# Opening of a two-layer decoder kernel: constants in two loads, weights issued earlier, keys' signs later, dequantisation in two waits

## What was changed

The table of constants is reordered, so that those needed first (identity, ones, epsilons, rounding constants, the exponent of minus a half, cut from 64 columns to 8) stand in front: 269 columns of 128 rows. ScalarE's queue loads these alone; the rest is loaded by SyncE's queue behind the first sublayer's projection weights and counts into their semaphore, whose waits go from 48 to 64. SyncE issues the qkv weights and bias ahead of the taps. VectorE casts two constants instead of four; ScalarE casts the other two (causal, before) later, behind the signs of the projection weights. ScalarE signals the signs of the qkv weights at once, copies the first transposed rows, and takes the keys' signs (a regrouped copy) after that; TensorE waits for them only ahead of the matmuls that use them. The projection signals once after its first 512 columns and once after the last, and VectorE's dequantisation, which has two instructions of 512 columns, waits for each.

```diff
--- before.py
+++ after.py
@@ -62,9 +62,9 @@
 EXT = DS + DS // 2
 
 
-CONSTS = {"ident": 128, "ones": 128, "before": 128, "iota": 128, "causal": 64, "cos": 128,
-          "sin": 128, "minus_half": 64, "ln_eps": 1, "minus_one": 1,
-          "edges": 8, "lower": 64, "first_slot": 8, "round": 1, "unround": 1, "rms_eps": 1,
+CONSTS = {"ident": 128, "ones": 128, "minus_half": 8, "ln_eps": 1, "minus_one": 1, "round": 1, "unround": 1, "rms_eps": 1,
+          "before": 128, "iota": 128, "causal": 64, "cos": 128, "sin": 128,
+          "edges": 8, "lower": 64, "first_slot": 8,
           "token": 1, "code": 16, "unused": NT}
 CONST_AT = {}
 _at = 0
@@ -72,6 +72,7 @@
     CONST_AT[_name] = (_at, _at + _width)
     _at += _width
 NCONST = _at
+FIRST_CONSTS = CONST_AT["before"][0]
 
 
 def build(nc, a):
@@ -460,10 +461,10 @@
         @block.sync
         def _(sp):
             sp.dma_start(X[:, 0:2, :], a["x"][0:2, :, :].rearrange("b t c -> t b c")).then_inc(x_in[0], 16)
+            sp.dma_start(qkv_w, a["qkv_w"]).then_inc(qkv_in, 16)
+            sp.dma_start(qkv_b, rows("qkv_b", 3 * C)).then_inc(qkv_b_in, 16)
             sp.dma_start(taps, a["taps"]).then_inc(taps_in, 16)
             sp.dma_start(skip, a["d_skip"].rearrange("(h o) -> h o", o=1)).then_inc(taps_in, 16)
-            sp.dma_start(qkv_w, a["qkv_w"]).then_inc(qkv_in, 16)
-            sp.dma_start(qkv_b, rows("qkv_b", 3 * C)).then_inc(qkv_b_in, 16)
             sp.dma_start(X[:, 2:B, :], a["x"][2:B, :, :].rearrange("b t c -> t b c")).then_inc(x_in[1], 16)
 
             def toeplitz(h):
@@ -476,7 +477,8 @@
             sp.wait_ge(taps_stored, 16)
             toeplitz(0)
             toeplitz(1)
-            for dst, src in ((proj_w, a["proj_w"]), (proj_b, rows("proj_b", C)), (norm_w, rows("norm_w", C))):
+            for dst, src in ((proj_w, a["proj_w"]), (proj_b, rows("proj_b", C)), (norm_w, rows("norm_w", C)),
+                             (const[:, FIRST_CONSTS:], a["const"][:, FIRST_CONSTS:])):
                 sp.dma_start(dst, src).then_inc(w0_in, 16)
             for h in range(2, HS):
                 toeplitz(h)
@@ -597,7 +599,7 @@
                     pool.wait_ge(S["A_qk"], 2 * (t + 1) + 2)
                     conv_heads((2 * t + 2, 2 * t + 3))
                 if 0 <= t < B:
-                    pool.wait_ge(w0_in, 48)
+                    pool.wait_ge(w0_in, 64)
                     pool.wait_ge(S["A_xq"], t + 1)
                     add_proj_bias(slice(t, t + 1))
                 if 0 <= t - 3 < B - 1:
@@ -746,9 +748,7 @@
                 dve.wait_ge(normed, nth(j, p, before=B * s))
 
             dve.wait_ge(const_in, 16)
-            dve.tensor_copy(ident_bf[:, :], ident)
-            dve.tensor_copy(causal_bf[:, :], cst("causal")).then_inc(bf_made, 1)
-            dve.tensor_copy(before_bf[:, :], cst("before"))
+            dve.tensor_copy(ident_bf[:, :], ident).then_inc(bf_made, 1)
             dve.tensor_copy(ones_bf[:, :], ones)
             def x_scales(n, bs):
                 dve.wait_ge(x_in[n], 16)
@@ -780,7 +780,7 @@
 
             def projection_abs():
 
-                dve.wait_ge(w0_in, 48)
+                dve.wait_ge(w0_in, 64)
                 dve.tensor_reduce(wsc[:, 1:2], proj_w, AX.XY, ALU.add, apply_absolute_value=True).then_inc(w_abs, 1)
 
             def projection_scale():
@@ -790,9 +790,10 @@
                 dve.drain()
 
             def dequantise(b):
-                dve.wait_ge(S["A_qkv"], b + 1)
+                dve.wait_ge(S["A_qkv"], 2 * b + 1)
                 dve.scalar_tensor_tensor(qkv_of(b)[:, 0:2 * C], qkv_ps[:, 0:2 * C], x_step[:, b:b + 1],
                                          qkv_b[:, 0:2 * C], ALU.mult, ALU.add)
+                dve.wait_ge(S["A_qkv"], 2 * b + 2)
                 if b == 0:
                     dve.wait_ge(S["A_k_bias"], 1)
                 dve.scalar_tensor_tensor(qkv_of(b)[:, 2 * C:4 * C], qkv_ps[:, 2 * C:4 * C], x_step[:, b:b + 1],
@@ -1381,7 +1382,7 @@
             def copy(dst, src):
                 return act.activation(dst, src, ACT.Copy)
 
-            act.dma_start(const[:, :], a["const"]).then_inc(const_in, 16)
+            act.dma_start(const[:, 0:FIRST_CONSTS], a["const"][:, 0:FIRST_CONSTS]).then_inc(const_in, 16)
             act.sem_inc(conv_out, 2)
             act.sem_inc(normed, 2)
 
@@ -1435,12 +1436,12 @@
                     .then_inc(S["A_xq2T_sb"], 1)
 
             act.wait_ge(qkv_in, 16)
-            act.activation(qkv_sign, qkv_w, ACT.Sign)
+            act.activation(qkv_sign, qkv_w, ACT.Sign).then_inc(w_signed, 1)
+            copy_xqT(0)
             for k in range(KC):
                 last = act.activation(k_sign[:, k, :].rearrange("p (g d) -> p g d", g=H0),
                                       qkv_w[:, k, P:P + C].rearrange("p (d g) -> p g d", g=H0), ACT.Sign)
             last.then_inc(w_signed, 1)
-            copy_xqT(0)
             act.wait_ge(qkv_b_in, 16)
             copy(vk_b[:, C:2 * C].rearrange("p (g d) -> p g d", g=H0),
                  qkv_b[:, P:P + C].rearrange("p (d g) -> p g d", g=H0))
@@ -1448,8 +1449,10 @@
             copy_xqT(1)
             act.wait_ge(S["A_x_by"], 2)
             quantise_x(2)
-            act.wait_ge(w0_in, 48)
+            act.wait_ge(w0_in, 64)
             act.activation(proj_sign, proj_w, ACT.Sign).then_inc(w_signed, 1)
+            copy(causal_bf[:, :], cst("causal"))
+            copy(before_bf[:, :], cst("before")).then_inc(bf_made, 1)
 
             def extend_q(j, p):
                 x = bank(p, 0)[:, 0:C].rearrange("p (k h i) -> p k h i", k=KC, h=HS)
@@ -1691,10 +1694,13 @@
                 if b:
                     pe.wait_ge(S["A_deq"], b)
                 for lo, w in ((0, qkv_sign[:, :, 0:512]), (512, qkv_sign[:, :, 512:768]), (768, k_sign)):
+                    if b == 0 and lo == 768:
+                        pe.wait_ge(w_signed, 2)
                     for k in range(KC):
                         last = pe.matmul(qkv_ps[:, lo:lo + w.shape[2]], xqT[:, b, k, :], w[:, k, :],
                                          start=(k == 0), stop=(k == KC - 1))
-                last.then_inc(S["A_qkv"], 1)
+                    if lo != 512:
+                        last.then_inc(S["A_qkv"], 1)
 
             def score_sums(b):
 
@@ -1785,7 +1791,8 @@
                 if t == -1:
                     pe.wait_ge(w_abs, 2)
                     pe.matmul(PS[:, 4, 1:2], ones, wsc[:, 1:2], start=True, stop=True).then_inc(w_abs_sum, 1)
-                    pe.wait_ge(w_signed, 2)
+                    pe.wait_ge(w_signed, 3)
+                    pe.wait_ge(bf_made, 2)
                 if 0 <= t - 2 < B:
                     project(t - 2)
                 if 0 <= t + 1 < B:
```

## The computation

```python
def _bitlinear(x, w, b):
    w_scale = jnp.maximum(jnp.mean(jnp.abs(w)), 1e-05)
    w_q = sign(w)                      # straight-through form in the reference
    x_scale = jnp.maximum(jnp.max(jnp.abs(x), axis=-1, keepdims=True), 1e-05)
    x_q = round(x / x_scale * 127.0)
    return einsum('...i,oi->...o', x_q, w_q) * (x_scale * w_scale / 127.0) + b

qkv = _bitlinear(x, qkv_w, qkv_b)      # 256 -> 768, 16 heads of 16
attn = softmax(einsum('blhd,blgd->blhg', q, k) * scale)   # over heads, token by token
local = einsum('blhg,blgd->blhd', attn, v)
out = _bitlinear(_rmsnorm(local, norm_w), proj_w, proj_b)
x = layernorm(x + out)
```

## The kernel as it stood

| | |
|---|---|
| median of 3 runs | 652.02 us (651.77 to 652.04) |
| profiled execution's own time | 651.26 us |
| its span in the profile | 649.5 us |
| busy, share of the span | PE 87%, DVE 70%, POOL 48%, ACT 39% |
| VectorE busy, 0 to 16 us | 7.50 us of 16 |
| VectorE busy, 16 to 32 us | 14.85 us of 16 |
| VectorE busy, 32 to 250 us | 176.34 us of 218 |
| DMA, 0 to 16 us | 77% of the 16 engines' time, 273 GB/s |

### Its profile

One profiled execution on the slowest core, in us unless ns is written; L12 is line 12 of the kernel. 1 busy time (PEld: TensorE's weight loads), 2 busy tenths in 40 slices (PEclk: granted clock), 3 DMA queues, 4 the chain that ended last, 5 costly groups with the idle time before them and its releaser, 6 DMA issues.

```text
span 649.5 us, 11405 instructions
## 1 busy us (share of the span) xinstructions
PE 565.1 (87%) x4043; PEld 456.5 (70%) x4043; DVE 455.4 (70%) x982; ACT 251.2 (39%) x736; POOL 313.6 (48%) x387
## 2 busy tenths in 40 slices
PE   1799979885889899998789999999999889988782
PEld 0687758774788566665778898898898577766672
DVE  4999999999874732221777777776754468888846
ACT  3323323323323333332042532542443468676420
POOL 0135566676633077765376767767755122121201
PEclk9999989996879999999799999999999999999867
DMA  7200000253002233502100001400000000000001
GB/s 269 62 20 18 17 17 17 45 219 130 9 26 82 111 105 118 200 26 89 33 18 16 2 17 50 179 1 2 0 2 1 9 10 19 10 10 18 2 1 66
DMA packets 15177, 33.19 MB, mean 51 GB/s; under 512 B 2609, under 2 KB 11601, under 8 KB 14225
## 3 DMA queue, kind: packets, MB, share of 16 engines
q1 hardware_dynamic: 12768, 25.91, 11.9%
q0 software_dynamic: 2208, 6.03, 3.0%
q10 hardware_dynamic: 144, 0.52, 0.3%
HBM read 27.32 MB, written 5.14 MB: 50 GB/s over the span
## 4 chain that ended last, share of the span: by engine, by line
PE 37%; issue 26%; POOL 11%; DVE 11%; POOLq 8%; ACT 3%; DMA 2%; DVEq 2%; SPq 0%; ACTq 0%
PE PS L2044 7%; PE PS L2002 6%; PE PS L1912 4%; PE PS L2018 3%; POOL WK L306 3%; PE PS L1763 2%; POOLq L584 2%; POOL shift L571 2%; POOLq L589 2%; PE PS L1933 2%; POOL X L548 2%; PE PS L2028 1%; ACT WK L1575 1%; PE PS L1931 1%; PE PS L2037 1%
## 5 line engine op out<-in xcount | busy, mean ns | idle before, releaser
L1382 ACT ACTIVATE WK<-PS 128x256 f32<-128x256 f32 (+4 forms) x158 | 65.0, 450 | 75.2 <-PE PS L2028 14.3
L2002 PEld LDWEIGHTS PS<-XT,big 128*128 128x128 f32 x512 | 61.3, 197 | 9.6 <-DVE WK L1210 6.2
L2002 PE MATMUL PS<-XT,big 128*128 128x128 f32 x512 | 65.5, 283 | 2.6 <-DVE WK L1183 2.1
L1575 ACT ACTIVATE WK<-PS,nmx 128x64 f32<-128x64 f32 (+1 forms) x128 | 41.5, 353 | 64.3 <-DVE nmx L1218 64.3
L2044 PE MATMUL PS<-big,WK 128*128 128x256 f32 x256 | 56.7, 380 | 0.7 <-ACT WK L1382 0.7
L2044 PEld LDWEIGHTS PS<-big,WK 128*128 128x128 f32 x256 | 48.1, 190 | 7.7 <-ACT WK L1382 1.5
L544 POOL TENSOR_TENSOR ve<-mv,const 128x1 f32<-128x1 f32 x16 | 3.0, 190 | 102.8 <-DVE mv L743 102.8
L306 POOL TENSOR_TENSOR WK<-down 128x320 f32<-128x320 f32 x32 | 22.0, 720 | 61.8 <-DVE WK L812 61.8
L689 POOL TENSOR_TENSOR WK<-WK 128x512 f32<-128x512 f32 x32 | 41.2, 1287 | 19.0 <-DVE WK L1210 19.0
L1210 DVE TENSOR_TENSOR WK<-PS,const 64x512 f32<-64x512 f32 x64 | 44.1, 688 | 0.9
L1720 PE MATMUL PS<-WK,const 128*128 128x256 f32 x192 | 42.6, 380 | 0.3 <-DVE WK L857 0.2
(11 more groups left out here) (316 smaller groups left out, 1393.3 us busy)
## 6 DMA issues: line engine op xcount, KB each, us to landing
gu_w<-in_gu_w SPq DMA_DIRECT2D x1, 3528.0 KB, 11.3
WK<-taps_dram SPq DMA_DIRECT2D x16, 128.0 KB, 2.9
WK<-in_expert_down_w SPq DMA_DIRECT2D x1, 2048.0 KB, 7.7
big<-in_wq SPq DMA_DIRECT2D x1, 2048.0 KB, 7.7
big<-in_wo SPq DMA_DIRECT2D x1, 2048.0 KB, 7.8
signs<-back_dram SPq DMA_DIRECT2D x8, 256.0 KB, 2.8
down<-in_ctxE SPq DMA_DIRECT2D x1, 1536.0 KB, 12.0
x_dram<-X SPq DMA_DIRECT2D x8, 128.0 KB, 1.7
```

Source lines behind the costliest of these rows:

```text
L1382: return act.activation(dst, src, ACT.Copy)
L1575: last = act.activation(weights(i)[:, n * w:(n + 1) * w], PS[:, k, n * w:(n + 1) * w], ACT.Exp, bias=nmx[:, b % 2, h:h + 1], scale=D1 ** - ...
L2002: last = pe.matmul(item_ps(2 + i)[:, n * T:(n + 1) * T], wq[:, k, c:c + D1], XT[:, b % 2, k, :], start=(k == 0), stop=(k == KC - 1))
```

## Expected

VectorE was taken to set the pace in the first 27 us, its gain reaching the end. Terms of 0.7, 1.3 and 0.3 us sum to 2.3, less a few tenths downstream 2.1: 649.9 us, range 648.8 to 651.3.

## On the chip

About level: a run takes 0.37% less time than it did.

| | before | after |
|---|---|---|
| median | 651.96 us (8 runs, 651.0 to 652.93) | 649.47 us (8 runs, 648.94 to 650.65) |
| ratio of the runs, 95% interval | | 0.9963 [0.9953, 0.9972] |
| profiled execution, its span | 651.26, 649.5 us | 650.55, 648.7 us |

By the ratio the gain is 2.4 us, with an interval of 1.8 to 3.1 us (0.0037 times 651.96, and so on). So the gain is read by milestones in the traces, not by the spans.

What follows compares the result with a forecast made beforehand.

Steps and rivals of the forecast that it cites:

- The loads on VectorE: Opening, up to the weights' reduction on VectorE: earlier weights and row scales, held back by two casts, gain 0.7 us.
- How the weights land sooner: Opening loads: 376 KB moved away and issue about 1 us sooner bring the qkv weights' landing from 8.28 to near 7.1 us.
- The keys' signs in the path: Before the first transposes: taking the keys' signs out gives, together with the split wait, about 1.3 us of VectorE's idle.
- the 1.3 us that it gave to the first projection: VectorE's 2.24 us idle before its first dequantisation: about 1.3 us goes, by moved keys' signs and the earlier-released first half.
- may still wait a few tenths: First dequantisation: its second half may still wait a few tenths of a us after the first half is released early.
- The second dequantisation: VectorE's 0.42 us idle before the second dequantisation at 26.85: the split removes most of it, say 0.3 us.
- Two casts on ScalarE: Behind the projection's signs: the casts cost ScalarE about 0.6 us and hold TensorE's convolution back as much.
- A few tenths lost downstream: Behind the opening: a few tenths of the summed 2.3 us are lost, leaving 2.1 us.
- The feared wait: Later constants, 376 KB, land only at about 26 us: VectorE and ScalarE stand over 3 us, ending at about 653.3 us.

## Looking back

### Why the prediction was right, and where it was not

The forecast was 649.9 us, a gain of 2.1; measured were 649.47 us and 2.4 us (1.8 to 3.1). Direction and size hold. Of its steps, two had the cause wrong, and that the sum still came out near is in part luck.

**The main cause.** VectorE paces the first 130 us: from 28 to 128 us it waited for no other engine in the kernel before, so what it gained ahead of them stayed. Its first dequantisation came 2.52 us sooner (10.90 instead of 13.42). Of this 1.67 us is an earlier projection (9.72 instead of 11.39), because the weights were there at 6.41 us instead of 8.28 and the row scales began at 4.52 instead of 5.46. 0.85 us is the split wait (VectorE waits for the first 512 columns of the projection only, and not for all 1024): from the projection's first matmul to the first dequantisation 1.18 us instead of 2.03. With the loads alone added to the kernel before, that dequantisation moved by 1.73 us and the end by 2.1 us (ratio 0.9968, 0.9957 to 0.9979); with the split wait alone by 1.07 us, 0.22 of them from weights that landed sooner, and the end by 1.4 us (0.9979, 0.9968 to 0.9989). The order of the signs alone moved it by 0.67 us, and the end not measurably (1.0002, 0.9992 to 1.0013). With the split wait taken away from the changed kernel the end is clearly later (0.9986, 0.9975 to 0.9997, against 0.9963, 0.9953 to 0.9972). Taking away both changes of the loads (the constants in two, the weights ahead of the taps) costs 0.85 us in the opening, but at the end the two cannot be told apart (0.9974, 0.9962 to 0.9986).

**The loads on VectorE, forecast 0.7 us: measured 0.99** (the mean of the weights began at 7.30 instead of 8.29). The term was under-sized, for the constants and x themselves landed sooner too: the first cast began at 3.99 us instead of 4.94, and x landed 3.8 us after its issue instead of 4.7. The smaller load of constants beside x is what did it: x took 3.6 to 3.8 us in all five kernels with the constants in two loads, and 4.5 to 4.7 in all five with one. The Trainium skill, "DMA: Bandwidth & Descriptors", section "Queues, rings and completion order", says that each DMA engine takes turns between the queues that it has work for. The trace agrees: x and the constants were on two queues, and the less there was on the one, the sooner x landed on the other.

**How the weights land sooner: this step failed.** The forecast laid the landing to 376 KB less beside them, with a microsecond of earlier issue, and put it near 7.1 us. It was 6.41. With the constants in two loads but the taps still first the weights landed at 8.25 us, no sooner than before; with the constants in one load and the weights first, at 7.21. So the order of the loads on the one queue was the larger part. It brought the issue 0.96 us forward, and the rest is a shorter way from issue to landing: 5.1 to 5.2 us in the four traces with both changes, 5.6 to 6.1 in the six others. In the microsecond from 4 to 5 us, with the constants in two loads, the engines moved 154 GB/s with the small loads of the taps and the skip factors in front and 410 without. For VectorE neither step counts alone (mean of the weights at 8.23 with the constants in one load, 8.25 with the taps first), since it must have both x and the weights early.

**The keys' signs in the path: this step failed.** The forecast credited them with part of the 1.3 us that it gave to the first projection. With the keys' signs put first again and the rest kept, the first dequantisation came at 10.93 instead of 10.90. ScalarE had the weights early enough to do both before TensorE was through with the mean. Only with late weights was the order worth something, 0.67 us at most: in the kernel with it alone the weights had landed 0.47 us sooner as well, and between two kernels with late weights and the split wait it moved the projection by 0.61 us. Loads and signs remove the same wait. So the sum came out near for the wrong reason, by luck: idle before the first dequantisation fell by 1.53 us, 0.85 from the split wait and 0.68 from the early weights' effect on ScalarE.

**The second half of the first dequantisation "may still wait a few tenths": right, but smaller.** It started 0.77 us after the first half instead of 0.67, so it waited 0.1 us.

**The second dequantisation, forecast 0.3 us: measured 0.43.** The lead went from 2.42 to 2.85 us there. The terms so add up to 2.85 us where the forecast had 2.3.

**Two casts on ScalarE, forecast 0.6 us there and as much for TensorE: not so.** ScalarE's next work started 0.87 us after the signs of the projection weights instead of 0.52, and TensorE's convolution was not held: it started 1.02 us after the second projection, 1.01 before.

**"A few tenths lost downstream": right in size, for a reason not foreseen.** 0.4 us went between 28 and 42 us, where VectorE stood 0.48 us at an instruction that waited for nothing the profile shows. The gap, 0.38 or 0.48 us near 39 us, is in the traces of all five kernels with the constants in two loads, and in none of the five with one. The five with the gap also have two casts fewer in VectorE's program. A second gap near 117 us was 0.53 us or only 0.17, by kernel. So against the kernel with only the loads undone, the 0.85 us of the loads at the second score products had shrunk to 0.14 us by the last dequantisation (124.67 against 124.53). What fills these gaps was not shown. One candidate is open to a test: in the five traces with the gap near 39 us, a DMA queue that the profile calls "instruction" moved a packet within two microseconds behind it (from 39 to 40 us in the changed kernel), and in the other five before 37 us; near 117 us packets and gaps do not go together in every trace.

**The feared wait** for the later constants cost nothing: they landed at 21.5 us, not at 26, and were asked for at 22.37. They were 348 KB; the forecast counted 376, of which 28 are not loaded any more.

What stays open is how the 2.4 us at the end divide. The intervals are 0.6 to 1 us to either side. Two kernels that have the early loads but not the split wait, and differ in the order of the signs alone, have the same opening (first dequantisation at 11.69 and 11.64, last at 125.23 and 125.19) and ended at ratios of 0.9968 and 0.9986, whose intervals barely overlap. Shares finer than a microsecond are read from the milestones, one execution each, and hold for the opening only.

### What to carry to other kernels

Where an engine needs two inputs for one step, bring both forward or neither, and read in the trace which lands last after each move. Try large loads that start the chain ahead of small ones on the same queue, and release a consumer of two instructions in two steps if the producer is slow. Gains that remove the same idle time don't add: test each alone and each taken away.

### What was not expected of the hardware

- Two small loads (23.9 KB over 16 rows, and 16 single words) ahead of a 768 KB load on one queue moved its landing from 6.41 to 8.25 us, though they were issued in 0.96 us. With the larger load of constants beside it the same order was worth less: 7.21 us with the small loads behind it, 7.81 to 8.28 in four traces with them in front. Of the 1.84 us with the small load of constants, 0.88 are more than the later issue, and what they are was not shown.
- TensorE's clock. The four matmuls of the first projection took 1.48 to 1.49 us in all ten kernels, and those of the second 0.81 where the granted clock was 1.00, and 1.49 in three where it had fallen to 0.50. So the opening ran at the lower level, 1.2 GHz, although the granted clock of that stretch reads 1.00 in the profile. The Trainium skill, "TensorE: Matmul & The Clock Gate", section "Part 1: The HAM clock gate", has 1.2 GHz as the clock of an idle, cold array. The durations agree (TensorE ran its first matmul at 6.90 us in the changed kernel, and the projection at 9.72); the granted clock in the profile's rows does not.
- In four of the ten profiled executions, one of each kernel, that clock fell to 0.50 between 22 and 30 us, and in six it stayed at 1.00. Idle of TensorE before the second projection does not sort them: it stood 1.92 to 2.38 us in the four with a fall, and 1.59, 1.85 and 2.78 to 2.99 us in the six without. In the changed kernel with the keys' signs put first again the fall cost 0.75 us at the second score products.
- VectorE's gaps of 0.17 to 0.53 us that the profile calls "issue" came and went with small changes of its program, and took back 0.7 us that earlier loads had gained.
